# Grouped-query attention with a gate: projection by token tiles, weighted values in two halves, a loop hint

**Profiler page.** One profiled execution on the slowest core, in us unless ns is written; L12 is line 12 of the kernel. 1 busy time (PEld: TensorE's weight loads), 2 busy tenths in 40 slices (PEclk: granted clock), 3 DMA queues, 4 the chain that ended last, 5 costly groups with the idle time before them and its releaser, 6 DMA issues.

```text
span 3531.5 us, 71428 instructions
## 1 busy us (share of the span) xinstructions
PE 3339.9 (95%) x21187; PEld 1108.3 (31%) x21187; DVE 2922.6 (83%) x3285; ACT 2470.1 (70%) x4770; POOL 499.5 (14%) x425
## 2 busy tenths in 40 slices
PE   7999999979999999999999999999999999999996
PEld 3555555532222222222222222222222222222222
DVE  5555555579998989898989898989898999999992
ACT  2444444428887878787878787878787878787785
POOL 3444444410000000101010101010101000000001
PEclk9999999979999999999999999999999999999999
DMA  3222222222222222221222222221313121222211
GB/s 100 83 83 82 82 83 83 83 71 61 62 76 63 73 63 73 63 77 59 82 59 82 63 73 75 68 86 53 92 48 88 50 85 54 87 56 87 59 56 50
DMA packets 323493, 253.51 MB, mean 72 GB/s; under 512 B 126848, under 2 KB 283776, under 8 KB 323200
## 3 DMA queue, kind: packets, MB, share of 16 engines
q1 hardware_dynamic: 323200, 249.56, 24.1%
HBM read 155.06 MB, written 93.32 MB: 70 GB/s over the span
## 4 chain that ended last, share of the span: by engine, by line
PE 54%; issue 7%; DVE 6%; SPq 4%; DMA 3%; ACT 2%; ACTq 1%; DVEq 0%; POOL 0%; POOLq 0%
PE psum L907 24%; PE psum L895 18%; PE psum L123 10%; DVE minus_max L152 5%; SPq L101 2%; ACT o_sum L978 2%; PE psum L918 2%; DMA outputs<-o_sum 1%; SPq L103 1%; DVE y_b L1013 1%; DMA sum_b<-outputs 1%; PE psum L130 1%; ACT probs L987 1%; ACTq L986 0%; DVE inv_b L1004 0%
## 5 line engine op out<-in xcount | busy, mean ns | idle before, releaser
L987 ACT ACTIVATE probs<-psum 128x512 f32<-128x512 f32 x4096 | 2135.9, 605 | 570.0 <-PE psum L895 565.9
L152 DVE TENSOR_REDUCE minus_max<-psum 128x1 f32<-128x1024 f32 x2048 | 2397.5, 1218 | 116.5 <-PE psum L123 90.0
L895 PE MATMUL psum<-q_stack,k_stack 50*128 50x512 f16 x4096 | 1222.9, 386 | 72.8 <-issue 48.6
L907 PE MATMUL psum<-probs,v_ones 128*32 128x512 f32 x8192 | 1104.3, 611 | 12.7 <-ACT o_sum L978 2.7
L123 PE MATMUL psum<-k_stack,q_stack 48*128 48x512 f16 x4096 | 1013.7, 391 | 57.7 <-DVE minus_max L152 22.2
L895 PEld LDWEIGHTS psum<-q_stack,k_stack 50*128 50x128 f16 x4096 | 307.7, 94 | 1202.6 <-ACT probs L987 991.6
L1065 POOL TENSOR_TENSOR o_norm_t<-o_b,inv_wide 128x1024 f32<-128x1024 f32 x32 | 75.4, 2358 | 2182.1 <-DMA inv_wide<-inverses 2182.1
L123 PEld LDWEIGHTS psum<-k_stack,q_stack 48*128 48x128 f16 x4096 | 209.7, 94 | 448.3 <-DVE minus_max L152 357.1
L442 DVE SCALAR_TENSOR_TENSOR h_t<-psum,silu_gate 128x512 f32<-128x512 f32 x192 | 132.8, 692 | 225.4 <-ACT silu_gate L673 225.4
L564 PE MATMUL psum<-xn_high,w_half 128*128 128x512 f16 x768 | 293.0, 382 | 9.4 <-issue 9.4
L564 PE MATMUL psum<-xn_low,w_half 128*128 128x512 f16 x768 | 292.8, 381 | 0.0
(11 more groups left out here) (70 smaller groups left out, 1237.7 us busy)
## 6 DMA issues: line engine op xcount, KB each, us to landing
q_stack<-q_parts SPq DMA_DIRECT2D x768, 64.0 KB, 2.4
outputs<-o_sum SPq DMA_DIRECT2D x128, 256.0 KB, 2.2
x_t<-x SPq DMA_DIRECT2D x32, 512.0 KB, 4.4
q_parts<-parts SPq DMA_DIRECT2D x64, 256.0 KB, 2.1
gate_rows<-gate_t SPq DMA_DIRECT2D x32, 512.0 KB, 3.1
x_b<-x SPq DMA_DIRECT2D x16, 1024.0 KB, 8.8
gate_b<-gate_rows SPq DMA_DIRECT2D x16, 1024.0 KB, 10.8
o_b<-outputs SPq DMA_DIRECT2D x64, 256.0 KB
```

What stands on the lines that cost most here:

```text
L152: self.nc.vector.tensor_reduce(self.minus_max[:, half, unit:unit + 1], self.psum[:, bank:bank + 2].rearrange("p a n -> p (a n)"), AX.X, AL ...
L895: pe.matmul(psum[:, n % S_BANKS], maxima.k_stack[rows, g, kt * P:(kt + 1) * P], maxima.q_stack[rows, g, half, HEAD_AT[j]], start=True, sto ...
L907: ins = pe.matmul(psum[32 * j:32 * j + 32, O_BANK], maxima.v_ones[:, g, kt], probs[:, kt % NR, HEAD_AT[j]], start=(kt == 0), stop=(kt == K ...
L987: nc.scalar.activation(probs[:, kt % NR, j], psum[:, (PER_GROUP * s + j) % S_BANKS], ACT.Exp, scale=SCORE_SCALE).then_inc(exp_done, 1)
```

**Old kernel.**

- median of 3 runs: 3537.99 us (3531.51 to 3539.0)
- profiled execution, its time: 3533.27 us
- span of its trace: 3531.5 us
- TensorE matmul, busy: 3339.9 us (95%)
- VectorE, busy: 2922.6 us (83%)
- ScalarE, busy: 2470.1 us (70%)
- mean granted TensorE clock: 0.981

**Task.**

```python
xn = _layernorm(x, axis=-1)                          # x: 16 x 1024 x 256, fp32
# attention: 16 query heads in 4 groups, head size 16
q, k, v = xn @ Wq, xn @ Wk, xn @ Wv                  # k and v shared by the 4 heads of a group
weights = softmax(q @ k^T * HEAD_DIM ** -0.5)
s = (weights @ v) @ Wo
# feed-forward part with int32 weights, scaled by 1 / 127
h = silu(xn @ w_gate^T) * (xn @ w_up^T)
g = silu(h @ w_down^T)
out = x + s * g
```

**Modification.** The loops over batches are made with a hint on the back edge, for five engines. The two matmuls of a maximum unit go to the row tiles in the order 1, 0. The projection of 512 tokens, one turn of the ring with 16 matmuls, becomes four turns of one token tile each, in steps 3 to 6 of the first and second half; the gating on VectorE follows by tile. The reciprocal of the sums comes one step later. The weighted values of a step are made in two halves of 256 queries, after score 1 and after score 2.

```diff
-        for tile in range(2):
+        for tile in (1, 0):
...
-            found += {(0, 6): ["project0"], (1, 4): ["project1"]}.get((hs, kt), [])
+            found += [f"project{hs}{kt - 3}"] if hs < 2 and kt in range(3, 3 + QT) else []
...
-            def weighted_values(b, at):
+            def weighted_values(b, at, part):
...
-                pe.wait_ge(exp_done, PER_GROUP * (slot + 1) + exp0)
-                if kt == 0:
+                if part == 0:
+                    pe.wait_ge(exp_done, PER_GROUP * (slot + 1) + exp0)
+                if kt == 0 and part == 0:
                     pe.wait_ge(o_copied, HALF_STEPS * b + at // KT + copied0)
+                queries = slice(part * BANK // 2, (part + 1) * BANK // 2)
                 for j in range(PER_GROUP):
-                    ins = pe.matmul(psum[32 * j:32 * j + 32, O_BANK], maxima.v_ones[:, g, kt],
-                                    probs[:, kt % NR, HEAD_AT[j]], start=(kt == 0), stop=(kt == KT - 1))
-                ins.then_inc(av_done, 1)
-
-            def project(b, hq, use, at, settled):
+                    ins = pe.matmul(psum[32 * j:32 * j + 32, O_BANK, queries], maxima.v_ones[:, g, kt],
+                                    probs[:, kt % NR, HEAD_AT[j], queries], start=(kt == 0 and part == 0),
+                                    stop=(kt == KT - 1 and part == 1), skip_group_check=True)
+                if part == 1:
+                    ins.then_inc(av_done, 1)
+
+            def project(b, hq, t, use, at, settled):
...
-                for t in range(QT):
-                    for k in range(2):
-                        ins = pe.matmul(psum[:, bank + t // 2, (t % 2) * dim:(t % 2 + 1) * dim],
-                                        o_norm_t[:, hq, k, t * P:(t + 1) * P], wo[:, k],
-                                        start=(k == 0), stop=(k == 1))
+                for k in range(2):
+                    ins = pe.matmul(psum[:, bank, 0:dim], o_norm_t[:, hq, k, t * P:(t + 1) * P], wo[:, k],
+                                    start=(k == 0), stop=(k == 1))
                 ins.then_inc(y_done, 1)
...
+                        if j > 0 and j < 3 and (s >= LAG or not first):
+                            weighted_values(b, s - LAG, j - 1)
                         if j == 1:
-                            if s >= LAG or not first:
-                                weighted_values(b, s - LAG)
...
-            with pe.Fori(1, batches - 1) as b:
+            with nc.Fori(1, batches - 1, engines=(pe.engine,), hint_back_edge=True) as b:
...
-                dve.wait_ge(y_done, 2 * b + hq + 1)
-                bank, tiles = ring_bank(at), slice(hq * QT, (hq + 1) * QT)
-                nc.vector.tensor_tensor(y_b[:, tiles].rearrange("p t d -> p (t d)"),
-                                        psum[:, bank:bank + 2].rearrange("p a n -> p (a n)"),
-                                        gate_b[:, tiles].rearrange("p t d -> p (t d)"),
+                tile = hq * QT + t
+                dve.wait_ge(y_done, KT * b + tile + 1)
+                nc.vector.tensor_tensor(y_b[:, tile], psum[:, ring_bank(at), 0:dim], gate_b[:, tile],
                                         ALU.mult).then_inc(maxima.ring_free, 1)
...
-                    if kt == 5 and hs == HALF_STEPS - 1:
+                    if kt == 6 and hs == HALF_STEPS - 1:
                         invert_sums(b, 0)
-                    if kt == 5 and hs == 0 and not first:
+                    if kt == 6 and hs == 0 and not first:
                         invert_sums(b - 1, 1)
```

More of the change, by code:

```diff
@@ L872, in _ @@
             batch(0, True, False)
-            with sp.Fori(1, batches - 1) as b:
+            with nc.Fori(1, batches - 1, engines=(sp.engine,), hint_back_edge=True) as b:
                 batch(b, False, False)
@@ L951, in batch @@
                                 else:
-                                    project(b - 1, int(name[-1]), base + at, at, not has_maxima(hs, last))
+                                    project(b - 1, int(name[-2]), int(name[-1]), base + at, at,
+                                            not has_maxima(hs, last))
                                 at += 1
@@ L962, in _ @@
             for s in range(SLOTS, SLOTS + LAG):
-                weighted_values(batches - 1, s - LAG)
+                for part in range(2):
+                    weighted_values(batches - 1, s - LAG, part)
             for hq in range(2):
-                project(batches - 1, hq, base + at, at, True)
-                at += 1
+                for t in range(QT):
+                    project(batches - 1, hq, t, base + at, at, hq + t > 0)
+                    at += 1
         @block.scalar
@@ L994, in _ @@
             batch(0, True)
-            with act.Fori(1, batches) as b:
+            with nc.Fori(1, batches, engines=(act.engine,), hint_back_edge=True) as b:
                 batch(b, False)
@@ L1004, in invert_sums, with gate @@
                 nc.vector.reciprocal(inv_b[:, half], sum_b[:, half]).then_inc(inv_done, 1)
-            def gate(b, hq, at):
-                if hq == 0:
+            def gate(b, hq, t, at):
+                if hq + t == 0:
                     dve.wait_ge(residual_in, 32 * (b + 1))
                     dve.wait_ge(stored, 16 * b + stored0)
-                dve.wait_ge(y_done, 2 * b + hq + 1)
-                bank, tiles = ring_bank(at), slice(hq * QT, (hq + 1) * QT)
-                nc.vector.tensor_tensor(y_b[:, tiles].rearrange("p t d -> p (t d)"),
-                                        psum[:, bank:bank + 2].rearrange("p a n -> p (a n)"),
-                                        gate_b[:, tiles].rearrange("p t d -> p (t d)"),
+                tile = hq * QT + t
+                dve.wait_ge(y_done, KT * b + tile + 1)
+                nc.vector.tensor_tensor(y_b[:, tile], psum[:, ring_bank(at), 0:dim], gate_b[:, tile],
                                         ALU.mult).then_inc(maxima.ring_free, 1)
@@ L1035, in batch @@
                                 else:
-                                    gate(b - 1, int(name[-1]), at)
+                                    gate(b - 1, int(name[-2]), int(name[-1]), at)
                                 at += 1
-                    if kt == 5 and hs == HALF_STEPS - 1:
+                    if kt == 6 and hs == HALF_STEPS - 1:
                         invert_sums(b, 0)
-                    if kt == 5 and hs == 0 and not first:
+                    if kt == 6 and hs == 0 and not first:
                         invert_sums(b - 1, 1)
@@ L1044, in _ @@
             batch(0, True, False)
-            with dve.Fori(1, batches - 1) as b:
+            with nc.Fori(1, batches - 1, engines=(dve.engine,), hint_back_edge=True) as b:
                 batch(b, False, False)
             base, at = batch(batches - 1, False, True)
-            gate(batches - 1, 0, at)
+            for t in range(QT):
+                gate(batches - 1, 0, t, at + t)
             invert_sums(batches - 1, 1)
-            gate(batches - 1, 1, at + 1)
+            for t in range(QT):
+                gate(batches - 1, 1, t, at + QT + t)
         @block.gpsimd
@@ L1070, in batch @@
                 if not first:
-                    add_x(0, base + at + ring_use(first, last, "project0"))
+                    add_x(0, base + at + ring_use(first, last, f"project0{QT - 1}"))
                     normalise(b - 1, 1)
-                    add_x(1, base + at + ring_use(first, last, "project1"))
+                    add_x(1, base + at + ring_use(first, last, f"project1{QT - 1}"))
                 normalise(b, 0)
@@ L1077, in _ @@
             batch(0, True, False)
-            with pool.Fori(1, batches - 1) as b:
+            with nc.Fori(1, batches - 1, engines=(pool.engine,), hint_back_edge=True) as b:
                 batch(b, False, False)
@@ L1081, in _ @@
             base, at = ring_start(batches - 1, False)
-            add_x(0, base + at + ring_use(False, True))
+            add_x(0, base + at + ring_use(False, True) + QT - 1)
             normalise(batches - 1, 1)
-            add_x(1, base + at + ring_use(False, True) + 1)
+            add_x(1, base + at + ring_use(False, True) + 2 * QT - 1)
 def build(nc, x, w_q, w_k, w_v, w_o, w_gate_t, w_up_t, w_down_t, out):
```

**Effect.** The edit cost 4.1% of the run time.

The changed kernel takes 3684.56 us (median of 4 runs, 3674.41 to 3692.65) against 3538.49 us before (also 4 runs, one more than in the table above); the ratio is 1.0411 with a 95% interval of 1.0393 to 1.0428. The profiled execution took 3692.65 us and spans 3690.8 us, at a mean granted clock of 0.958 (0.981 before).

A forecast was written before the change was run, and what follows sets the result against it. The prediction took VectorE to bound the attention loop. Its terms, 47 (reciprocal) + 46 - 44 (projection by tiles) + 52 (hint) = 101 us, shaded to 95, gave 3443 us, range 3400 to 3505.

The forecast's parts named there:

- Twice some 0.6 us, inside the slack.: Steady attention step: eight matmuls of 1.07 us become two halves of some 0.6 us, within TensorE's 0.35 us wait.
- the alternating order of the tiles: Maximum units in the steady step: alternating tiles were to widen TensorE's 0.35 us of slack; no size given.
- The hint, forecast at 52 us: Loop's back edges: the hint removes the issue wait and most of what follows, 13 edges at 4 us, 52 us gained.
- Takes away the edge's issue wait: Loop's edge: the hint removes the 3.67 us in which TensorE waits for nothing the trace shows.
- The later reciprocal and the projection by tiles, forecast at 47 + 46 - 44 us: Per batch, 15 times: reciprocal's 3.15 us and projection's 3.09 us waits go; shorter gatings and refills give back 2.9 us.
- one wait of 0.3 us per gating: Eight short gatings per batch: each leaves TensorE about 0.3 us short for refilling the ring, +2.4 us per batch.
- The rival that was named: Steady steps: halves cost 0.5 us, TensorE bounds, some 1000 steps grow 0.15 us, about 3590 us; chance of slower 0.11.

**Why the prediction was wrong.**

The forecast was 3443 us, range 3400 to 3505, with 0.85 for faster; measured were 3684.56 us, 4.1% slower. The main cause is that the two halves of the weighted values stand apart, with a score and a maximum unit between them: with them whole and all the rest of the change in place the kernel took 3498.4 us, 186 us less; with the halves alone added to the kernel before it took 3664.09 us, 3.5% more than before. What the forecast said of the rest of the change had the right sign (0.9868 of before) and half the size.

- **"Twice some 0.6 us, inside the slack."** This is the step that failed: the forecast held that the two halves fit into the 0.35 us that TensorE waits in each step. Each half took 0.57 us up to the next score, 1.14 us in all, as forecast. What was left out is what stood around it. While the weighted values are one block, score 2, the second maximum unit, score 3, the next score 0, the next maximum unit and score 1 follow one another directly, two at a time: with the halves back to back the weighted values took 1.00 us and TensorE still waited 0.33 us for VectorE in the step. Apart, the second half cuts this row of eight matmuls into five and three, which took 0.76 and 0.53 us; four pairs in one row would need about 0.98 us (an estimate from the starts 0.22 us apart and the 0.31 us ahead of a half). That is 0.31 us more for the neighbours and 0.14 us for the halves, 0.45 us against 0.35 us of slack: the step has no wait left and takes 2.43 us instead of 2.39. Nor did the alternating order of the tiles widen the slack, which the forecast had counted on: with whole values and the new order the wait was 0.34 us. The cost of a split is read from the whole step, not from the duration of what is split.
- **The slack was not spare.** The time in which TensorE waited was also what let it refill the ring behind each short turn. Where VectorE does only 0.42 us of gating or 0.6 us of splitting maxima, TensorE must come round fast; with the second half in the way the idling behind a gating was 1.01 us instead of 0.33, behind a turn of the maxima 0.73 instead of 0.18. Summed over a batch of the trace, VectorE idled 10.2 us around the gatings, 7.0 us at the turns of the maxima and 8.1 us at the other reductions, most of them near the loop's edge; with whole values these were 5.3, 1.4 and 3.3 us. With both halves ahead of the turn in those steps alone the kernel took 3616.1 us: these waits fell, others appeared ahead of the turn, and 68 us came back.
- **The clock.** The forecast did not reckon with it. Behind the pause at the loop's edge TensorE ran at half clock for 10 to 20 us per edge instead of 3 to 7, in all 212 us instead of 61; with whole values it was 27 us. At half clock a step took 4.37 us (two reductions 1.98 and 2.39 us apart) instead of 2.43, so the 185 us more at that level than with whole values cost about 82 us, an estimate (185 x (1 - 2.43 / 4.37)), somewhat under half of the 186 us between the two kernels. The rest is lost at full clock. The Trainium skill says under "Part 1: The HAM clock gate" of "TensorE: Matmul & The Clock Gate" that the clock is gated by the recent activity of the array and has two levels; the trace agrees with 0.50 and 1.00, and shows that TensorE counted as busy for 4.00 of 4.00 us while the clock stayed low. That the halves prolong the low stretch is shown: the four kernels with halves apart, in all or in 48 of 64 steps, have 150 to 249 us of half clock, the four without (the kernel before among them) 27 to 85 us. Why they do, the records don't show, and it stays open.
- **The hint, forecast at 52 us.** Beside the halves no effect of it is seen (3679.39 us without it, 3684.56 with it); with whole values it is worth one per cent, some 35 us: 0.9868 of before with it, 0.9969 without, and TensorE's wait at the edge 2 us instead of 3.4. "Takes away the edge's issue wait" was too much: it shortens it. The traces show what goes with this wait: blocks of instructions that are fetched at the edge. In every kernel TensorE went on 1.7 to 2.1 us after the last block had landed; with whole values the hint left one block there instead of two, and with the halves apart there was one with the hint and without. The Trainium skill says in "Instruction fetch mechanics" of "Runtime: NRT & Kernel Launch" that a taken branch outside the instructions at hand stalls the engine until they are fetched; a wait of 3.7 us for nothing but the issue, once per loop turn, agrees. Why the loop with sixteen matmuls per step fetches one block there even without the hint, and later in the pause than the loop with whole values and the hint, the records don't show.
- **The later reciprocal and the projection by tiles, forecast at 47 + 46 - 44 us.** Both waits went. What they gave back was mis-sized: the forecast had one wait of 0.3 us per gating, but there are two, 0.34 us ahead of it for the projection and 0.33 us behind it for the refill, and the gating takes 0.42 us and not 0.37. Per batch that is 8 x 0.67 us of waits and 8 x 0.42 - 2 x 1.22 us of gating, 6.3 us, against 6.2 us of waits removed. Together with the order of the tiles, which was never tried by itself, these two parts are worth 0.3%, some 11 us, and not the 49 us of the forecast: whole values without the hint took 0.9969 of before.
- **The rival that was named** (TensorE becomes the bound, 0.15 us per step, 3590 us, chance 0.11) had the right bound and the wrong sizes. An ordinary step grew by 0.04 us, not by 0.15; the rest of the loss is the waits at the short turns and the half clock behind the edge, which the rival did not have.

**What to carry to other kernels.**

Splitting a block of matmuls costs what its neighbours lose, so read the overlap around it from a whole step, and count the slack of the feeding engine as spent where the consumer's pieces get short. Where a loop's edge makes TensorE pause, look at the granted clock behind the pause before and after any change that fills TensorE: the low stretch grew here from 7 to 17 us although the pause got shorter, from 3.67 to 2.80 us. Turning one long turn of a ring into four short ones removed one wait of about 3 us and made two of about 0.3 us at each short turn; add up both.

**What was not expected of the hardware.**

Matmuls of 256 columns in place of 512 cost TensorE nothing in the step while they stand in a row (1.00 us for sixteen as for eight; the kernel took 36 us more, most of it at the loop's edge), and some 150 us of kernel time more when other matmuls stand between them. The wait of TensorE at the loop's edge depends on the body: 3.7 us in the kernel before, 2.9 us in the changed kernel, with or without the hint, 3.1 us with the halves together and the hint, 2 us with whole values and the hint, 3.4 us with whole values and without it. It ends 1.7 to 2.1 us after the last block of instructions has landed, at all 13 back edges of all eight traces. And the clock, once low, stayed at 1.2 GHz for up to 20 us in the changed kernel while the profile shows TensorE as busy (4.00 of 4.00 us).
